# Squares of a depthwise convolution's output read from SBUF instead of PSUM, and a new order of ScalarE's work

## The diff under test

The squares of the convolution's output no longer read and overwrite the PSUM tile; they read the output tile in SBUF, with minus the mean as bias (a new small tile `neg_d`) in place of the shift less the mean, and write into the scratch tile that the other squares use. They leave `unload` and become `count_d`, which ScalarE runs one step later, behind the squares of the scan's sum. ScalarE's order around the taps becomes output, then copy of the staged rows, then (at the top of the next step) relu. The taps now wait for the output's move instead of for the squares; the output buffer is kept until its squares are counted. At the end of a stage one `count_d` follows the last `count`.

```diff
+            neg_d = sb("neg_d", [P, GI])
...
                     act.wait_ge(moved, n + 1)
                     if n >= 1:
                         act.wait_ge(counted, n)
+                        if dw is not None:
+                            act.wait_ge(d_counted, n)
                     act.activation(seen[:, :], summed_x[:, n % 2, :], ACT.Square, bias=neg[:, i:i + 1],
                                    accum_out=sums[:, i, 1, k:k + 1]).then_inc(counted, 1)
...
                     act.wait_ge(conved, n + 1)
                     if n >= 2:
                         act.wait_ge(o_out[n % 2], 64 * (n // 2))
+                        act.wait_ge(d_counted, n - 1)
                     act.activation(flat(out[:, n % 2, :, :]), flat(ps_d[:, :, :]), ACT.Identity, bias=dw["shift"][:, e:e + 1],
                                    accum_out=sums_d[:, e, 0, k:k + 1]).then_inc(evac, 1)
+
+                def count_d(n):
+                    e, k = n // ND, n % ND
                     act.wait_ge(evac, n + 1)
-                    act.activation(flat(ps_d[:, :, :]), flat(ps_d[:, :, :]), ACT.Square, bias=dw["shift_near"][:, e:e + 1],
+                    act.wait_ge(counted, n + 1)
+                    act.activation(seen[:, :], flat(out[:, n % 2, :, :]), ACT.Square, bias=neg_d[:, e:e + 1],
                                    accum_out=sums_d[:, e, 1, k:k + 1]).then_inc(d_counted, 1)
...
                     if n >= 1:
                         move(n - 1)
                         count(n - 1)
+                        if dw is not None:
+                            count_d(n - 1)
                     if dw is not None:
+                        unload(n)
                         if n + 1 < STEPS:
                             place(n + 1)
-                        unload(n)
                 rectify(STEPS - 1)
                 move(STEPS - 1)
                 count(STEPS - 1)
+                if dw is not None:
+                    count_d(STEPS - 1)
...
                 if dw is not None:
+                    dve.tensor_scalar(neg_d[:, :], dw["mean"], -1.0, None, ALU.mult).then_inc(signed, 1)
                     prepare(0)
...
                     if t0 == 0:
                         wait_alone(pe, placed, n + 1, passed)
                         if not start:
-                            wait_alone(pe, d_counted, n, passed)
+                            wait_alone(pe, evac, n, passed)
```

More of the change, by code:

```diff
@@ L1013, in unload @@
                         act.wait_ge(o_out[n % 2], 64 * (n // 2))
+                        act.wait_ge(d_counted, n - 1)
                     act.activation(flat(out[:, n % 2, :, :]), flat(ps_d[:, :, :]), ACT.Identity, bias=dw["shift"][:, e:e + 1],
                                    accum_out=sums_d[:, e, 0, k:k + 1]).then_inc(evac, 1)
+                def count_d(n):
+                    e, k = n // ND, n % ND
                     act.wait_ge(evac, n + 1)
-                    act.activation(flat(ps_d[:, :, :]), flat(ps_d[:, :, :]), ACT.Square, bias=dw["shift_near"][:, e:e + 1],
+                    act.wait_ge(counted, n + 1)
+                    act.activation(seen[:, :], flat(out[:, n % 2, :, :]), ACT.Square, bias=neg_d[:, e:e + 1],
                                    accum_out=sums_d[:, e, 1, k:k + 1]).then_inc(d_counted, 1)
                 act.wait_ge(small, 16 * (2 * Q + 1))
-                act.wait_ge(signed, 2)
+                act.wait_ge(signed, 2 if dw is None else 3)
                 if dw is not None:
```

## The computation

```python
def _gn(v, G=16, eps=1e-5):                      # group norm: mean and variance of channel pairs
    g = v.reshape(B_, G, C_ // G, H_, W_)
    m = jnp.mean(g, axis=(2, 3, 4), keepdims=True)
    s = jnp.var(g, axis=(2, 3, 4), keepdims=True)
    return ((g - m) / jnp.sqrt(s + eps)).reshape(v.shape)

# layer 1: four directional scans, out[i] = relu(w * out[i-1] + x[i]), then
ctx = jnp.concatenate([lc, rc, uc, dc], axis=1)
out = jnp.maximum(jnp.einsum('bkhw,ck->bchw', ctx, conv_w) + conv_b, 0.0)

# layer 2: kernels from the pooled input, one 3x3 kernel for each image and channel
pooled = x.mean(axis=(2, 3))
kernels = (jax.nn.relu(pooled @ w1 + b1) @ w2 + b2).reshape(b, NK, K, K)
out = lax.conv_general_dilated(xg, wgt, (1, 1), [(pad, pad), (pad, pad)], feature_group_count=b * NK, ...)

x = x + _L1_conv_ref(_gn(x), ...)
x = x + _L2_conv_ref(_gn(x), ...)                # the convolution's output, x included, goes to layer 3
x = x + _L3_conv_ref(_gn(x), ...)                # its norm needs mean and variance of that output
```

## The kernel as it stood

| | before |
|---|---|
| median of 3 runs | 9521.05 us |
| profiled execution: its time | 9517.94 us |
| profiled execution: its span | 9516.3 us |
| TensorE matmuls busy | 7683.6 us (81%) |
| VectorE busy | 7301.7 us (77%) |
| ScalarE busy | 4190.1 us (44%) |
| taps of the convolution in these stages (line 1165) | 987.2 us busy, 267.3 us idle before them |
| output of the convolution (line 1014), 96 times | 1951 ns each |
| squares of the convolution (line 1017), 96 times | 1942 ns each |
| copy of the staged rows (line 1007), 96 times | 2338 ns each |
| relu (line 983), 128 times | 1962 ns each |

### Its profile

One profiled execution on the slowest core, in us unless ns is written; L12 is line 12 of the kernel. 1 busy time (PEld: TensorE's weight loads), 2 busy tenths in 40 slices (PEclk: granted clock), 3 DMA queues, 4 the chain that ended last, 5 costly groups with the idle time before them and its releaser, 6 DMA issues. The chain is left out here.

```text
span 9516.3 us, 265417 instructions
## 1 busy us (share of the span) xinstructions
PE 7683.6 (81%) x115142; PEld 3936.5 (41%) x115142; DVE 7301.7 (77%) x6469; ACT 4190.1 (44%) x2982; POOL 1028.3 (11%) x1557
## 2 busy tenths in 40 slices
PE   8968885888888888666599789979987588888987
PEld 4553332333333333222244445434455355555554
DVE  7647776999999999799688588768833577777773
ACT  4410001444444444344366466646621455555553
POOL 0001110000000000011011111111100022222222
PEclk9979997999999999888799899989989899999999
DMA  9769996797887978677599799889978588999998
GB/s 324 251 176 349 350 337 164 214 236 223 214 234 209 242 222 218 187 197 198 142 276 274 203 264 276 238 222 274 272 173 204 99 164 167 170 171 170 171 169 132
DMA packets 1445059, 2087.96 MB, mean 219 GB/s; under 512 B 720966, under 2 KB 1091084, under 8 KB 1366924
## 3 DMA queue, kind: packets, MB, share of 16 engines
q1 hardware_dynamic: 1227404, 1534.59, 61.6%
q0 software_dynamic: 165632, 512.34, 21.4%
q10 hardware_dynamic: 51712, 37.76, 1.4%
HBM read 1390.67 MB, written 693.64 MB: 219 GB/s over the span
## 5 line engine op out<-in xcount | busy, mean ns | idle before, releaser
L700 PE MATMUL ve_ps<-ve_S,held_w_dir 128*128 128x512 f32 x2048 | 1146.0, 643 | 496.4 <-DVE ve_S L686 490.1
L1052 DVE TENSOR_TENSOR_SCAN sd_S<-sd_gate,sd_xn 128x2048 f32<-128x2048 f32 x256 | 1131.7, 4421 | 355.4 <-PE sd_ps L1118 314.7
L1165 PE MATMUL sd_ps_d<-sd_tile,sd_diag 32*32 32x512 f32 x27648 | 987.2, 612 | 267.3 <-ACT sd_ps_d L1017 152.0
L675 DVE TENSOR_TENSOR_SCAN ve_S<-ve_gate,ve_xn 128x1024 f32<-128x1024 f32 x512 | 1145.3, 2279 | 72.8 <-DMA ve_gate<-gates 46.6
L681 DVE TENSOR_TENSOR_SCAN ve_M<-ve_gate,ve_S 128x1024 f32<-128x1024 f32 x512 | 1145.2, 2278 | 2.8 <-DVE ve_S L678 2.8
L1056 DVE TENSOR_TENSOR_SCAN sd_M<-sd_gate,sd_S 128x2048 f32<-128x2048 f32 x256 | 1132.7, 4425 | 8.8
L1614 PE MATMUL ga_ps<-ga_rows,ga_w_att 32*32 32x512 f32 x28672 | 1022.5, 620 | 120.8 <-DMA ga_rows<-maps 88.5
L701 PE MATMUL ve_ps<-ve_M,held_w_neg 128*128 128x512 f32 x2048 | 1113.5, 627 | 0.0
L784 ACT ACTIVATE ve_img<-ve_ps 128x1024 f32<-128x1024 f32 x256 | 491.9, 1922 | 1328.6 <-PE ve_ps L701 1328.6
L700 PEld LDWEIGHTS ve_ps<-ve_S,held_w_dir 128*128 128x128 f32 x2048 | 393.2, 202 | 1115.5 <-issue 606.9
L1165 PEld LDWEIGHTS sd_ps_d<-sd_tile,sd_diag 32*32 32x32 f32 x27648 | 504.2, 104 | 724.3 <-issue 570.7
(11 more groups left out here) (191 smaller groups left out, 10353.4 us busy)
## 6 DMA issues: line engine op xcount, KB each, us to landing
ve_gate<-gates SPq DMA_DIRECT2D x518, 512.0 KB, 5.5
sp_xin<-x SPq DMA_DIRECT2D x128, 1024.0 KB
iv_xin<-x SPq DMA_DIRECT2D x128, 1024.0 KB, 15.4
x<-iv_xin POOLq DMA_DIRECT2D x128, 1024.0 KB, 8.7
ve_img<-x SPq DMA_DIRECT2D x64, 2048.0 KB
pb<-ve_img SPq DMA_DIRECT2D x64, 2048.0 KB
sd_x_in<-x SPq DMA_DIRECT2D x512, 256.0 KB, 11.3
sd_pb_in<-pb SPq DMA_DIRECT2D x512, 256.0 KB, 5.1
```

Source lines behind the costliest of these rows:

```text
L675: dve.tensor_tensor_scan(flat(S[:, d, :], r), flat(gate[d], r), flat(xn, r), 0.0, ALU.mult, ALU.add).then_inc(step, 1)
L700: nc.tensor.matmul(out, w_pos[:, first + d, :], S[:, d, e], start=(d == 0 and extra is None), stop=False)
L1052: dve.tensor_tensor_scan(order(S[:, d, :], d), order(g, d), order(xs, d), 0.0, ALU.mult, ALU.add).then_inc(step, 1)
L1165: last = nc.tensor.matmul(ps_d[C * j:C * j + C, q, :].rearrange("p (r w) -> p r w", w=W), diag[C * q:C * q + C, tap, :], tile[C * q:C * q ...
```

## Forecast, written ahead of the run

The prediction took TensorE to set the pace in the three scan-and-convolution stages, losing time waiting for ScalarE's squares. It summed 9521 - 120 + 7 = 9408 us and put down 9412 us, range 9380 to 9465.

## Timing with the edit

New time over old: 0.988, so faster.

The kernel with the change takes 9411.87 us, the median of 4 runs (9410.39 to 9415.04), against 9519.77 us of the kernel before beside it: a ratio of 0.988, with a 95% interval of 0.9868 to 0.9892. That is 108 us, inside the range and within 1 us of the forecast. That the forecast was hit so closely is luck: the terms behind it came out otherwise, as the next rows and the experiments show.

What follows compares the result with a forecast made beforehand.

Steps and rivals of the forecast that it cites:

- the wait for the squares goes: Scan-and-convolution stages: TensorE's wait before the next taps for ScalarE's squares of the PSUM tile, 152.0 us in 92 waits, goes.
- the squares fit into time in which ScalarE waited for the taps: ScalarE before the tile copy: the moved square needs 1.94 + 0.2 us and just fits the 3.57 us of waiting.
- 0.35 us of each wait stays: Turn behind the two early taps: relu must await the backward mix, so about 1.0 of 1.35 us is got back.
- TensorE, not VectorE, sets the pace before: Three stages, 96 steps of 22.8 us: VectorE's forward scan waits for TensorE's mix 314.7 us in 108 waits.
- loads land late in the shorter step: Shorter steps pack transfers closer; with late loads or a late square, 0.5 us in 92 steps, about 9574 us; slower 0.04.
- the last squares cost 7 us at the ends of the stages: End of each stage: the moved square stands behind the last other square, 3 x 2.2 = about 7 us back.
- 120 for the wait: Taps' wait in the three stages: 1.3 of the mean 1.65 us got back, times 92 = 120 us saved.

## Afterwards

### Why the prediction was right in sum, and where its terms were off

The main cause is as forecast: the squares of the convolution's output stood on ScalarE between the end of the taps and the relu, and the next taps waited for them. Before the change ScalarE ran copy, output, squares and relu in a row from the taps' end, 6.3 us up to the relu, while TensorE needed about 5.9 us for its forward and backward mix and then waited, 152.0 us in 92 waits. Reading SBUF did not make the squares quicker (2007 ns against 1942); it let them run later, without holding the PSUM tile. With the squares alone moved the three stages take 84.7 us less (the kernel 9413 us); with the order alone changed, the squares still in the chain, 33.9 us less (the kernel 9471 us); with both 118.2 us less (the kernel 9412 us, against 9520).

Point by point, what the prediction held:

- That the wait for the squares goes, and that the squares fit into time in which ScalarE waited for the taps: right. No wait for the squares is left, and ScalarE, done with them at 5627.26 in a plain step of the profile after, still waited 1.30 us for the taps.
- That 0.35 us of each wait stays, since the turn needs the relu and the relu the backward mix: too careful. A step of 21.26 us became one of 19.81, so 1.45 us were got back where 1.0 was forecast for this step and 1.3 on average. The relu does start when the mix ends, 2.58 us after the start of the backward mix instead of 3.66. The rest lies in the turn: before, the two early taps, late themselves, ran until 5676.84, past the relu's end at 5676.21, and the turn's matmuls, started at 5676.36, took 1.54 us among them. After, these taps are through and the turn takes 1.16 us. From relu's start to the last part of the turn (line 1152 before, 1165 after) it was 3.58 us (5674.25 to 5677.83) and is 3.20 (5633.84 to 5637.04). The start of the backward mix and the turn, from the timeline before and then after:

```profile
5670.59 1.43 PE L1118 MATMUL sd_ps<-sd_S,sd_w_pos 32*32 32x512 f32 x28
...
5676.36 1.54 PE L1149 MATMUL sd_ps<-sd_y,sd_eye 32*32 32x512 f32 x32
...
5677.83 3.70 PE L1152 MATMUL sd_ps<-sd_x_in,keep_ident 128*128 x8
```

```profile
5631.26 1.44 PE L1131 MATMUL sd_ps<-sd_S,sd_w_pos 32*32 32x512 f32 x29
...
5637.04 0.70 PE L1165 MATMUL sd_ps<-sd_x_in,keep_ident 128*128 x1
```

- That TensorE, not VectorE, sets the pace before, in steps of 22.8 us: this step of the prediction failed. The 22.8 us were a whole stage, its start included, over 32; from output to output it was 21.77. The pace was that of a loop, taps, three operations of ScalarE, relu, turn, taps; and in 67 of 96 steps the copy at its head was held by VectorE, in 14 by a load, with the output behind it. So the steps before were not 21.26 us but 21.77 on average, and putting the output ahead of the copy, to which the prediction gave no worth, is worth 47 us in the stages and about 50 us in time where loads come in time.
- That loads land late in the shorter step was named as a risk and left out of the sum. It happened: every fourth step, two steps behind a burst of 2 MB of gates, the staged rows came late, and these steps are together 54 us longer than 19.81 us each (1777.3 - 87 x 19.81). With the gate loads spread over three steps and nothing else changed, the kernel with the change takes 9332 us instead of 9412, and the kernel before 9493 instead of 9517; in the three stages that is 57.4 and 15.4 us less. About 40 us of lateness is thus a new cost of the shorter step, and it is timing, not volume: the DMA engines' busy share was 1.00 with the waits and 1.01 without them. The Trainium skill, page "DMA: Bandwidth & Descriptors", section "Queues, rings and completion order", has each DMA engine take the descriptors of one issuer's row in ring order. The trace agrees: the packets of rows issued 12.6 us behind a gate burst began only 2.2 us after the last packet of the burst, and the rows landed some 20 us after their issue, against a median of 9.3 us.
- That the last squares cost 7 us at the ends of the stages: wrong, they cost nothing. At the end of a stage the last store takes longer than the squares, as these rows show, from the timeline before and then after:

```profile
5406.29 1.97 POOL L950 DMA_DIRECT2D x<-sd_x  x4 [11.65 <-ACT sd_x L991]
5409.29 0.16 DVE L1104 TENSOR_TENSOR early_mv<-sd_total,sd_square 128x4 f32<-128x4 f32 x1
5416.53 0.16 DVE L216 COPY early_norm<-st_ps 128x4 f32<-128x4 f32 x1 [7.08 <-PE st_ps L230]
```

```profile
5377.85 1.98 POOL L951 DMA_DIRECT2D x<-sd_x  x4 [9.94 <-ACT sd_x L992]
...
5379.78 2.00 ACT L1025 ACTIVATE sd_seen<-sd_out,sd_neg_d 128x2048 f32<-128x2048 f32 x1
...
5384.22 0.16 DVE L1117 TENSOR_TENSOR early_mv<-sd_total,sd_square 128x4 f32<-128x4 f32 x1
5388.16 0.16 DVE L216 COPY early_norm<-st_ps 128x4 f32<-128x4 f32 x1 [3.78 <-PE st_ps L230]
```

From the last store's issue to the next phase's first result it is 10.2 us before and 10.3 after, and 10.2 to 10.4 us at all three ends of either kernel. The extra squares and a longer close of the sums only shorten VectorE's wait, from 7.08 to 3.78 us.

The sum in rows: steps of 19.81 instead of 21.77 us on average would have given 87 x 1.96 = 171 us; late loads took 54 of them; 117 us are left in these steps, about 118 in the stages, and 108 in the measured time. The sum of the prediction, 113 us (9408 us; 9412 was put down), came from 120 for the wait and 7 for the ends. It was too small by about 50 us in the first, left out 54 us of late loads, and charged 7 us that didn't arise; the errors cancelled, by luck. The last 10 us, between the stages and the measured time, are no more than the spread outside the stages from execution to execution.

### What to carry to other kernels

When an engine stands in a chain between two of another's operations, add up all that it runs there in program order, and also what each of these waits for; work that nobody waits for should be moved out, and an operation that waits for a third engine should not stand ahead of one that is ready. A shorter step must be checked against when its loads are issued, not only how many bytes they are: a burst for which no step of 21.33 us waited (with the order alone changed, the copy waited for a load only at the three starts) cost 20.43 - 19.81 = 0.6 us a step in the shorter one. And an operation added at the end of a stage is charged only if it outlasts the last store.

### What the runs showed of the hardware

In these three stages the DMA engines' busy share did not tell whether transfers were the limit: in the same stretch of 550 us it was 0.94 at 274 GB/s before, 1.00 at 293 GB/s with the change, and 1.01 at 299 GB/s with the gate loads spread, where all but two of the waits for staged rows within the stages were gone. The Trainium skill, page "Perfetto Trace Analysis", section "Identifying the Most-Contended Engine", calls the occupancy of the 16 DMA engines misleading; these rows agree.

Squares of 128x2048 values took ScalarE 1942 ns from PSUM into PSUM and 2007 ns from SBUF into SBUF. The Trainium skill, page "ScalarE: Activation LUTs", section "Step-by-step: what each stage is for", says that ScalarE writes PSUM faster than SBUF. The sign agrees, though here source and destination changed together: the output, from PSUM into SBUF but by another function, took 1951 ns, only 9 ns more than the squares into PSUM, so these rows leave open how much of the 65 ns is the destination's. The 65 ns cost nothing, since the slower squares stand where ScalarE waits.
